# One decoder kernel with its loops written out, 32-row score matmuls and rotary halves kept in separate tiles

### What is the reference?

```
narrow heads (d = 8):   scores[h] = q[:, h] @ k[:, h].T        per sequence, 64 x 64, contraction over 8 channels
wide heads (d = 64):    q = x @ Wq.T + bq ; k = x @ Wk.T + bk  (1024 outputs each)
                        rot(z) = z * cos + [-z2, z1] * sin     z1, z2: the halves of 32 channels of a head
                        scores[h] = rot(q)[:, h] @ rot(k)[:, h].T / 8, contraction over 64 channels
```

### Which lines change?

The hardware loops of all engines become Python loops, so that each engine's program is one straight sequence, all semaphore targets are constants, and one bank book-keeper runs through all stages instead of starting anew in each. The four zero-padded copies of a narrow q or k are gone: ScalarE writes one copy, and each score matmul contracts 32 partitions, with the matmuls of two partition groups (two banks) alternating. For the wide heads, q and k are projected once, with the first halves of four heads in one 128-row tile and the second halves in the next; ScalarE evacuates a pair of tiles with its bias, VectorE multiplies the pair by sines and by cosines (128x512 at a time, from SBUF), GpSimd adds one product to the other with its halves reversed, and each score is two accumulating matmuls of 32 partitions. The two swapped weight tables, 1024 columns each, are no longer loaded. At the end of a first half of the wide scores TensorE waits for its own matmuls. In the diff the same replacement of a loop or of a bank call stands once for many places.

```diff
-          ("cosF", 64), ("sinF", 64), ("cosFq", 64), ("sinFq", 64), ("pos", 1), ("desc", 64),
-          ("before", 128), ("row", 1), ("rowgroup", 4), ("rowgroup_q", 4)]
+          ("cosF", 64), ("sinF", 128), ("cosFq", 64), ("sinFq", 128), ("pos", 1), ("desc", 64),
+          ("before", 128), ("row", 1)]
...
-       ("w3q", 1024), ("w3qs", 1024), ("w3k", 1024), ("w3ks", 1024), ("w3v", 1024), ("w3o", 1024),
+       ("w3q", 1024), ("w3k", 1024), ("w3v", 1024), ("w3o", 1024),
...
-    def __init__(self, eng, sig, g):
-        self.eng, self.sig, self.g, self.last = eng, sig, g, None
+    def __init__(self, eng, sig):
+        self.eng, self.sig, self.last = eng, sig, None
     def did(self, ins, sig=None):
         sig = sig or self.sig
         ins.then_inc(sig.sem, 1)
-        self.last = (sig, sig.made)
         sig.made += 1
+        self.last = (sig.sem, sig.made)
         return ins
     def sync(self):
-        sig, k = self.last
-        self.eng.wait_ge(sig.sem, sig.at(self.g, k))
+        self.eng.wait_ge(*self.last)
...
-            self.wait_read(pe, g, before)
-        self.claims[self.next] = key
-        self.slot[key] = self.next
+            self.wait_read(pe, *before)
+        self.claims[self.next] = g, key
+        self.place[g, key] = self.next
...
-            W.grouped4 = [t_b[:, 0, N], t_b[:, 1, N], t_b[:, 2, N], qT[:, N]]
             W.gT, W.o_tm = kT[0:E2, N], tiles(t_a[:, 2, N])
+            W.raw3 = mT[:, 2 * i:2 * i + 2, :]
+            W.sin3 = [t_a[:, 0:2, N], t_b[:, 0:2, N]]
...
+        S_ = A_ = B_ = C_ = D_ = R_ = E_ = Banks(
+            sig("psum_filled", 0), [sig("psum%d_read_by_act" % i, 0) for i in range(HALVES)],
+            [sig("psum%d_read_by_dve" % i, 0) for i in range(HALVES)], psum)
...
-            def wait_grouped(g, key, s, i):
-                if i < 3:
-                    RG = sig(("d_rowgroup", s), 12)
-                    pe.wait_ge(RG.sem, RG.at(g, 3 * GROUPED.index(key[0][0]) + i))
-                else:
-                    D_.wait_read(pe, g, key)
             def softmax_heads(g, t, s, W):
-                def scores(i):
-                    b = D_.claim(pe, g, (t, "s", i), "dve")
-                    wait_grouped(g, (t, "q"), s, i)
+                def scores(first):
+                    D_.wait_read(pe, g, (t, "q"))
                     for tt in range(2):
                         for e in range(2):
                             q = 2 * tt + e
-                            ins = mm(b[64 * e:64 * e + 64, 256 * tt:256 * tt + 256], seq(W.grouped4[i], q),
-                                     W.mT[:, :, SEQ * q:SEQ * q + SEQ])
-                    D_.fill((t, "s", i), ins)
+                            for i in (first, first + 1):
+                                if q == 0:
+                                    D_.claim(pe, g, (t, "s", i), "dve")
+                                b = D_.bank(g, (t, "s", i))
+                                r = slice(32 * i, 32 * i + 32)
+                                ins = mm(b[64 * e:64 * e + 64, 256 * tt:256 * tt + 256], seq(W.qT, q)[r, :],
+                                         W.mT[r, :, SEQ * q:SEQ * q + SEQ])
+                                if tt and e:
+                                    D_.fill(g, (t, "s", i), ins)
...
                 for n in range(7):
                     if 2 <= n < 6:
                         probs_turn(n - 2)
-                    if n < 4:
+                    if n in (0, 2):
...
-                        b = D_.claim(pe, g, (t, "s", n), "dve")
-                        wait_grouped(g, (t, "k"), s, n)
-                        for q in range(4):
-                            for e in range(2):
-                                o = SEQ * q
-                                ins = mm(b[64 * e:64 * e + 64, P * q:P * q + P], W.grouped4[n][:, o:o + SEQ],
-                                         W.mT[:, e:4:2, o:o + SEQ])
-                        D_.fill((t, "s", n), ins)
                     if n >= 1:
                         i = n - 1
                         D_.wait_read(pe, g, (t, "s", i))
                         mix(g, t, W, i, lambda tt, p, e: W.probsT[:, i % 2, P * (2 * tt + e) + 64 * p:P * (2 * tt + e) + 64 * p + 64])
+                    if n in (0, 2):
+                        D_.wait_read(pe, g, (t, "k"))
+                        for q in range(4):
+                            for e in range(2):
+                                o = SEQ * q
+                                for i in (n, n + 1):
+                                    if q == 0 and e == 0:
+                                        D_.claim(pe, g, (t, "s", i), "dve")
+                                    b = D_.bank(g, (t, "s", i))
+                                    r = slice(32 * i, 32 * i + 32)
+                                    ins = mm(b[64 * e:64 * e + 64, P * q:P * q + P], W.qT[r, o:o + SEQ],
+                                             W.mT[r, e:4:2, o:o + SEQ])
+                                    if q == 3 and e:
+                                        D_.fill(g, (t, "s", i), ins)
...
-                    for k, names in enumerate((("w3q", "w3qs"), ("w3k", "w3ks"))):
-                        for c in range(4):
+                    for k, name in enumerate(("w3q", "w3k")):
+                        for u in range(2):
+                            b = D_.claim(pe, g, (t, "p", k, u), "act")
                             for i in range(2):
-                                o = P * (4 * hh + c)
-                                full(D_, g, (t, "p", k, c, i), C[names[i]][:, o:o + P], W.xnT, "dve")
+                                o = P * (4 * hh + 2 * u + i)
+                                ins = mm(b[:, N2 * i:N2 * i + N2], C[name][:, o:o + P], W.xnT)
+                            D_.fill(g, (t, "p", k, u), ins)
...
-                    QK = sig(("d_rope64", s), 16)
-                    pe.wait_ge(QK.sem, QK.at(g, 8 * hh + 7))
+                        D_.fill(g, (t, "v", i), ins)
+                    yield
+                    QK = sig(("d_rope64", s), 8)
+                    pe.wait_ge(QK.sem, QK.at(g, 4 * hh + 3))
                     for odd in range(2):
-                        b = D_.claim(pe, g, (t, "s", odd), "dve")
+                        D_.claim(pe, g, (t, "s", odd), "dve")
                         settle(pe)
-                        r = slice(64 * odd, 64 * odd + 64)
-                        for tt in range(2):
-                            for p in range(4):
-                                for e in range(2):
-                                    q = 2 * tt + e
-                                    o = 256 * tt + 64 * p
-                                    ins = mm(b[64 * e:64 * e + 64, o:o + 64], seq(W.qk3[:, 0, p, :], q)[r, :],
-                                             seq(W.qk3[:, 1, p, :], q)[r, :])
-                        D_.fill((t, "s", odd), ins)
+                    HS = sig(("d_half_scores", s), 2)
+                    for w in range(2):
+                        for u in range(2):
+                            for tt in range(2):
+                                o = 256 * tt + 64 * (2 * u + w)
+                                for i in range(2):
+                                    for odd in range(2):
+                                        b = D_.bank(g, (t, "s", odd))
+                                        v = 32 * (2 * w + odd)
+                                        for e in range(2):
+                                            ins = mm(b[64 * e:64 * e + 64, o:o + 64],
+                                                     seq(W.qk3[:, 0, 2 * u + i, :], 2 * tt + e)[v:v + 32, :],
+                                                     seq(W.qk3[:, 1, 2 * u + i, :], 2 * tt + e)[v:v + 32, :], i == 0, i == 1)
+                                        if w and u and tt and i:
+                                            D_.fill(g, (t, "s", odd), ins)
+                        if w == 0:
+                            ins.then_inc(HS.sem, 1)
+                            pe.wait_ge(HS.sem, HS.at(g, hh))
...
-            with nc.tensor.Fori(0, GROUPS) as g:
+            for g in range(GROUPS):
...
-            def grouped(own, g, key, scale, bias, s, W):
-                b = D_.take(act, g, key)
-                for i in range(4):
-                    ins = nc.scalar.activation(W.grouped4[i], b[:, 0:N2], ACT.Identity, scale=scale[:, i:i + 1],
-                                               **({"bias": bias[:, i:i + 1]} if bias is not None else {}))
-                    if i < 3:
-                        own.did(ins, sig(("d_rowgroup", s), 12))
-                D_.done(own, key, ins)
...
-                grouped(own, g, (t, "k"), C["rowgroup"], bg1, s, W)
+                evac(D_, own, g, (t, "k"), W.qT, N2, bias=C["b1k"])
...
+                    QK = sig(("d_rope64", s), 8)
+                    for k, name in enumerate(("b3q", "b3k")):
+                        for u in range(2):
```

(91 more changed lines are left out.)

249 lines of the change are left out of this document (114 added, 135 removed), and 2 rows, old and new, of the table VECS.

### What does the profiler show before the change?

How to read it: one execution, slowest core, us unless ns; L and a number is a source line. 1 busy time by engine, 2 the same in 40 slices (tenths; PEclk the granted TensorE clock), 3 DMA queues, 4 the chain that set the end, 5 groups by cost and what they waited for, 6 DMA issues and landing times.

```text
span 1752.2 us, 34372 instructions
## 1 busy us (share of the span) xinstructions
PE 1346.0 (77%) x11577; PEld 1106.2 (63%) x11578; DVE 1019.5 (58%) x2735; ACT 649.5 (37%) x1315; POOL 351.3 (20%) x481
## 2 busy tenths in 40 slices
PE   4636247697999786979898779899977979998552
PEld 2525125476977564869776558787764778876442
DVE  6575886645269556461885655429746553596711
ACT  2525354432512543334135442441544425215121
POOL 2020202301034022010530320016102200340213
PEclk8556568898999897989998879899987898999576
DMA  8000012000000200000020000000200000002043
GB/s 280 13 13 12 18 72 97 1 1 1 1 1 9 97 2 1 1 1 1 1 95 11 2 1 1 1 1 1 103 3 1 1 1 1 1 2 97 13 125 79
DMA packets 39184, 51.21 MB, mean 29 GB/s; under 512 B 14105, under 2 KB 34785, under 8 KB 37473
## 3 DMA queue, kind: packets, MB, share of 16 engines
q1 hardware_dynamic: 37984, 46.86, 8.0%
q0 software_dynamic: 1024, 2.10, 0.4%
HBM read 40.56 MB, written 8.39 MB: 28 GB/s over the span
## 4 chain that ended last, share of the span: by engine, by line
issue 59%; PE 19%; DVE 11%; POOL 8%; DMA 1%; ACT 1%; POOLq 0%; DVEq 0%; SPq 0%; ACTq 0%
PE psum L412 16%; POOL rstd L1986 4%; PE psum L416 3%; POOL soft L2032 2%; DVE soft L1623 1%; POOL veps L1984 1%; POOL sorted_dram L2099 1%; POOL region_a L2102 1%; DVE region_b L1837 1%; DVE mx L1625 1%; DVE xn L1247 1%; DVE t_a L1826 1%; DMA y_sorted_dram<-region_a 1%; DVE rs L1850 1%; DVE t_b L1826 1%
## 5 line engine op out<-in xcount | busy, mean ns | idle before, releaser
L1984 POOL TENSOR_TENSOR veps<-mv,eps 128x2 f32<-128x2 f32 (+1 forms) x92 | 18.8, 205 | 918.5 <-DVE mv L1241 918.5
L416 PE MATMUL psum<-consts,xn 128*128 128x128 f32 x160 | 49.4, 392 | 161.2 <-DVE xn L1247 159.1
L412 PE MATMUL psum<-xnT,wd 128*128 128x256 f32 x608 | 167.1, 427 | 4.3 <-DVE soft L1623 4.3
L955 ACT ACTIVATE soft<-soft 128x512 f32<-128x512 f32 (+1 forms) x146 | 88.8, 608 | 193.5 <-POOL soft L2032 172.0
L416 PEld LDWEIGHTS psum<-consts,xn 128*128 128x128 f32 x160 | 25.6, 162 | 183.9 <-DVE xn L1247 144.2
L959 ACT ACTIVATE region_c<-psum,vecs 128x256 f32<-128x256 f32 x256 | 111.2, 475 | 81.2 <-PE psum L412 80.4
L2032 POOL TENSOR_TENSOR soft<-soft,mx 128x512 f32<-128x512 f32 x96 | 100.1, 1043 | 197.1 <-DVE mx L1625 197.1
L412 PEld LDWEIGHTS psum<-xnT,wd 128*128 128x128 f32 x608 | 122.7, 211 | 26.5 <-DVE soft L1623 7.5
L1642 DVE SCALAR_TENSOR_TENSOR xg<-psum,qT,xg 128x128 f32<-128x128 f32 x128 | 39.0, 346 | 164.2 <-PE psum L412 151.2
L412 PE MATMUL psum<-xnT,region_b 128*128 128x256 f32 x512 | 131.1, 403 | 0.0
L416 PE MATMUL psum<-consts,soft 128*128 128x128 f32 (+1 forms) x568 | 93.1, 291 | 42.0 <-DVE soft L1442 15.2
(11 more groups left out here) (348 smaller groups left out, 2685.9 us busy)
## 6 DMA issues: line engine op xcount, KB each, us to landing
region_b<-e2a_dram SPq DMA_DIRECT2D x4, 2048.0 KB, 8.1
region_b<-e2b_dram SPq DMA_DIRECT2D x4, 2048.0 KB, 12.6
wd<-wd_dram SPq DMA_DIRECT2D x1, 4454.0 KB, 24.2
region_b<-e_dram SPq DMA_DIRECT2D x1, 4096.0 KB, 12.5
sorted_dram<-hpad SPq DMA_DIRECT2D x1, 3072.0 KB, 13.2
region_c<-sorted_dram SPq DMA_DIRECT2D x12, 256.0 KB, 3.3
y_sorted_dram<-region_a SPq DMA_DIRECT2D x12, 256.0 KB, 3.3
region_a<-e1v_dram SPq DMA_DIRECT2D x1, 2048.0 KB, 7.9
```

Source lines behind the costliest of these rows:

```text
L412: return nc.tensor.matmul(o, l, r, start=start, stop=stop)
L416: return nc.tensor.transpose(o, i, ident[0:n, 0:n])
L955: own.did(nc.scalar.activation(o, i, f, **k), sig_)
L1984: own.did(G.tensor_tensor(W.veps[:, :], W.mv[:, :, 1], eps_c[:, 0:W.T], ALU.add))
```

### How long did it take before?

| what | value |
|---|---|
| time, median of 3 | 1756.86 us (1756.53 to 1759.48) |
| the profiled execution: span | 1752.2 us |
| TensorE matmul busy | 1346.0 us (77%) |
| TensorE weight load busy | 1106.2 us (63%) |
| VectorE busy | 1019.5 us (58%) |
| ScalarE busy | 649.5 us (37%) |
| GpSimd busy | 351.3 us (20%) |

### Did it help?

Slower: a run takes 4.1% more time than it did.

The changed kernel took 1832.53 us (median of 4, 1829.97 to 1834.78) against 1758.17 us for the kernel before on the same chip: a ratio of 1.0414, 95% interval 1.0394 to 1.0434. It is slower by 4.1%. The profiled execution has a span of 1827.7 us and a mean granted clock of 0.756; before it was 1752.2 us at 0.847.

What follows compares the result with a forecast made beforehand. TensorE and VectorE were both taken to bind where stage D prepares wide scores. Savings of 11 and 8 us made 19 an iteration, 76 in all; with 8 for straight programs, 1757 - 84 = 1673 us, range 1620 to 1720.

Steps and rivals of the forecast that it cites:

- the price of the narrow scores: Stage D, narrow attentions: scores cost 32 us an iteration; 16 us would go, of which 8 us was counted.
- half of the narrow scores' time goes: Narrow scores in stage D: if two partition groups run side by side, 16 of 32 us an iteration go.
- VectorE frees 9 us an iteration: Wide attention, stage D: 64 products taking 30.7 us become 32 of 128x512, at most 0.69 us each, 22 us.
- The 11 us an iteration from the projections: Wide projections, stage D: 32 of 64 calls dropped, 17.5 us; counted as 11 us with VectorE nearly as full as TensorE.
- the 7.2 us more that were allowed for: Wide scores, stage D: twice as many calls of half the depth, costing between 0 and 7.2 us more an iteration.
- The 8 us for straight programs: Whole kernel: dropping loop turns and target arithmetic saves an estimated 8 us; no large price found in the trace.
- The way to slower that was named: 32-row matmuls not overlapping, wide calls costing 7.2 us, longer-chain buffer stalls, code-loading stalls: about 1775 us; slower 0.08.

### Why was the prediction wrong?

The forecast was 1673 us, faster, between 1620 and 1720 us; the measured time is 1832.5 us, 4.1% slower, and outside of the range. The step that failed is the price of the narrow scores: they were halved in TensorE time at an unchanged clock, and a loss of clock was put at nothing without a reason.

**The main cause.** Narrow score matmuls that contract 32 partitions instead of 128 do not hold TensorE's clock. Where the narrow attentions run, the granted clock fell from 0.84 in the mean to between 0.60 and 0.72, most of the time at the 1.2 GHz level, while TensorE was busy 80% of the time; everything it does there, transposes and the matmuls with the values too, takes longer at the lower level (four transposes 1.12 us instead of 0.66). Written-out loops with only these scores added (and the single copy of q or k) went from 1734.2 to 1799.8 us, which is the larger part of the loss. With nothing changed in the slower kernel but all 128 partitions contracted in each such matmul (which leaves out the separation of the partition groups, so that a score is a sum over them), it went from 1832.5 to 1790.9 us and the clock there to 0.80. With the 32-partition matmuls issued twice, so that TensorE was busier than in any other version, the clock there was 0.63 and the time 1893.5 us. So the clock went with the number of partitions that a score matmul contracts, and not with TensorE's idle time. The Trainium skill, "TensorE: Matmul & The Clock Gate", section "What's actually happening", says that a monitor sets the clock by how busy the PE has been recently. Read as the engine's busy time, that would have kept the upper level with the doubled scores; the runs show that a busy engine is not enough.

**That half of the narrow scores' time goes was nearly right as a size, at the upper level.** 32 records of a 32-partition score took 1.10 us where 32 records of the old one took 1.97 us. What failed is that the price was then multiplied at an unchanged clock: five microseconds later the same 32 records took 1.98 us, at a clock of 0.50.

**That VectorE frees 9 us an iteration was wrong.** The 64 sine and cosine products of 0.48 us became 32 of 512 columns, counted at 0.69 us from an operation that reads PSUM. They took 33.5 us an iteration instead of 22, since the new ones read both inputs from SBUF: beside a GpSimd addition a cosine product took 1.75 us instead of 0.68 and the addition 1.65 instead of 1.27, one behind the other. The wide stage, from its first score to the last attention, took 60.3 us instead of 49.9, and the wide attention cost 34 us of the kernel's time. With the products made straight from PSUM, and with that ScalarE's copies gone, these 34 us were back (1768.0 to 1732.2 us, in a kernel with the narrow scores of before). Some of them can be VectorE's waits for the copies, 5.5 us an iteration; the two were not separated. The Trainium skill, "SBUF — State Buffer", section "Who interferes with whom", calls the port pair that the two engines share an exclusive lock and says that a VectorE instruction with two SBUF inputs contends with a GpSimd instruction that reads SBUF. The trace agrees: the cosine product, 0.68 us alone, takes 1.75 us and ends 0.54 us after the addition does.

**The 11 us an iteration from the projections did not come even without that collision.** With the products from PSUM and the narrow scores of before, TensorE dropped half of its wide q and k projections and the kernel was no faster than without the wide change (0.985 and 0.987 of before). In the second iteration the gain came ahead of the first wide score: 6.3 us less, with TensorE busy 75.5 instead of 82.4 us. Behind it 6.7 us were lost, at a clock of 0.82 instead of 1.00. The clock stood at 0.50 for the 10 us that begin with the end of the first wide scores, which contract 32 partitions too, and at 0.52 at the next ones. That they are the reason was not tested, nor how the 6.7 us divide between the clock, the doubled number of score matmuls (12.9 us of TensorE instead of 7.2 an iteration in the changed kernel, within the 7.2 us more that were allowed for) and the wait between their halves.

**The 8 us for straight programs were too small.** Written-out loops alone gained 22 us (ratio 0.987). At one turn of the loop over the four groups VectorE stood still for 3.24 us before its next instruction with nothing to wait for, and for 0.03 us once the loop was gone; stage D also started 5 us earlier. The turns could be read from the trace of the kernel before.

**The way to slower that was named** had its place in part right (the longer chain through ScalarE, VectorE and GpSimd) but not its reason, gave it 1775 us and a chance of 0.08, and did not name the clock; the 32-row matmuls did overlap, and written-out code gained time. The costs add up, though as sums of medians and not as a test of each part: 1734.2 us with written-out loops, 66 us for the narrow scores and 34 us for the wide attention make 1834 us, against 1832.5 measured. Of the 66 us, some 40 go with the number of partitions; the remaining 23 or so go with the order in pairs of banks or the single copy and stay open.

### What carries over to other kernels?

Before pricing a saving in TensorE at the upper clock level, ask what the stretch is left with: small matmuls that use a quarter of the array's rows can cost the clock of the whole stretch, and with it more than they save, so compare the granted clock there and not only the busy time. When products move from PSUM to SBUF inputs on VectorE while GpSimd works beside it, price them one behind the other (0.68 us became 1.75 here). A loop of a few long iterations can have a price at each turn (3.24 us of VectorE here), which the idle time without a releaser shows.

### What did the runs show of the hardware that was not expected?

- The granted clock fell from 0.94 to 0.50 between two stretches in which TensorE was busy 4.47 and 5.00 of 5 us and its scores contracted 32 partitions. It stood at 1.00 with scores of 128 partitions and 3.92 to 5.00 us busy, although 96 of the 128 held zeros in one operand.
- Two 32-partition matmuls on different partition groups and banks ran side by side: 32 records of 128 columns in 1.10 us against 1.97 us.
- VectorE with two SBUF inputs and GpSimd held each other up, the one that started later waiting for the other (a product went from 0.68 to 1.75 us, an addition from 1.27 to 1.65 us); with one input of the product in PSUM neither was delayed (0.48 and 1.27 us).
- A turn of a written loop had a price on VectorE: 3.24 us without a releaser at one turn, against 0.03 us between the same two instructions with the code written out.
